# The causal mask of the max pass in attention: from VectorE to a bf16 product on TensorE

**Profiler page.** One profiled execution on the slowest core, in us unless ns is written; L12 is line 12 of the kernel. 1 busy time (PEld: TensorE's weight loads), 2 busy tenths in 40 slices (PEclk: granted clock), 3 DMA queues, 4 the chain that ended last, 5 costly groups with the idle time before them and its releaser, 6 DMA issues. The chain is left out here.

```text
span 3495.3 us, 54455 instructions
## 1 busy us (share of the span) xinstructions
PE 3083.8 (88%) x18906; PEld 2090.4 (60%) x18906; DVE 2156.1 (62%) x5507; ACT 1437.7 (41%) x3160; POOL 1233.2 (35%) x1265
## 2 busy tenths in 40 slices
PE   5639999689999999999999999999998689749998
PEld 3438888545565565565555555555653467648887
DVE  8876666476656656656666666566565234376665
ACT  5613333134434435435345344344344344413333
POOL 5437776222323222222323223223231243225554
PEclk8769999889999999999999999999998889879999
DMA  6433331544344443443533533523422455323331
GB/s 214 166 35 101 102 104 58 162 122 132 101 117 121 115 123 108 119 115 106 138 110 97 160 88 91 163 85 100 130 79 61 163 184 186 124 41 101 105 106 41
DMA packets 190376, 400.00 MB, mean 114 GB/s; under 512 B 42375, under 2 KB 51591, under 8 KB 190113
## 3 DMA queue, kind: packets, MB, share of 16 engines
q1 hardware_dynamic: 156544, 328.53, 32.8%
q0 software_dynamic: 32032, 67.47, 6.3%
q10 hardware_dynamic: 1536, 0.53, 0.1%
HBM read 267.27 MB, written 157.02 MB: 121 GB/s over the span
## 5 line engine op out<-in xcount | busy, mean ns | idle before, releaser
L1391 ACT ACTIVATE att_probs<-banks 128x512 f32<-128x512 f32 (+3 forms) x1536 | 676.2, 499 | 716.8 <-PE banks L1646 712.1
L1498 DVE CUSTOM_DVE_ANT_0 banks<-banks,att_hide_k 128x128 f32<-128x128 f32 (+3 forms) x1024 | 491.9, 501 | 445.8 <-PE banks L1616 443.2
L1616 PE MATMUL banks<-att_ks,att_qs 96*128 96x512 f32 (+3 forms) x1536 | 572.7, 408 | 50.5 <-DVE att_mxp L1498 35.9
L1646 PE MATMUL banks<-att_qs,att_ks 97*128 97x512 f32 (+3 forms) x1536 | 537.4, 381 | 48.7 <-DMA att_qs<-att_mrow 20.6
L1321 POOL TENSOR_SCALAR_AFFINE_SELECT att_probs<-att_probs 128x512 f32<-128x512 f32 x256 | 162.4, 634 | 1143.3 <-ACT att_probs L1391 1143.3
L1616 PEld LDWEIGHTS banks<-att_ks,att_qs 96*128 96x128 f32 x1536 | 291.7, 195 | 407.1 <-DVE att_mxp L1498 203.1
L1501 DVE TENSOR_REDUCE att_mxp<-banks 128x1 f32<-128x512 f32 x512 | 349.9, 683 | 92.3 <-PE banks L1616 92.0
L1646 PEld LDWEIGHTS banks<-att_qs,att_ks 97*128 97x128 f32 x1536 | 293.5, 197 | 158.5 <-ACT att_probs L1391 76.7
L1667 PE MATMUL banks<-att_probs,att_v 128*32 128x512 f32 (+3 forms) x3072 | 346.3, 524 | 0.0
L1667 PE MATMUL banks<-att_probs,att_ones 128*32 128x512 f32 (+3 forms) x3072 | 332.1, 505 | 0.0
L934 DVE SCALAR_TENSOR_TENSOR ffn_expert_hs<-banks,ffn_xg,ffn_expert_hc 128x128 f32<-128x128 f32 x364 | 111.3, 347 | 231.5 <-ACT ffn_expert_hc L895 231.3
(11 more groups left out here) (219 smaller groups left out, 5591.8 us busy)
## 6 DMA issues: line engine op xcount, KB each, us to landing
att_qs<-rope_tmp SPq DMA_DIRECT2D x96, 512.0 KB, 7.6
att_ks<-rope_tmp SPq DMA_DIRECT2D x96, 512.0 KB, 13.5
ffn_route_x<-x SPq DMA_DIRECT2D x32, 1024.0 KB, 6.5
att_wqk<-weight_parts SPq DMA_DIRECT2D x32, 1024.0 KB, 6.2
rope_tmp<-att_roped_hi SPq DMA_DIRECT2D x64, 512.0 KB, 3.0
rope_tmp<-att_ra SPq DMA_DIRECT2D x64, 512.0 KB, 3.0
att_xt<-x SPq DMA_DIRECT2D x16, 1024.0 KB, 9.4
att<-att_acc SPq DMA_DIRECT2D x64, 256.0 KB, 4.6
```

The source lines that it names most:

```text
L1391: nc.scalar.activation(probs[:, t % 2, h, first:QB], s_bank[n % RING][:, first:QB], ACT.Exp, scale=SCALE).then_inc(exp_done, 1)
L1498: nc.vector.tensor_tensor_reduce(out=bank, in0=bank, in1=hide_k[:, QB - (k1 - k0):], scale=1.0, scalar=-BIG, op0=ALU.add, op1=ALU.max, acc ...
L1616: nc.tensor.matmul(w_bank[c % RING][:, 0:k1 - k0], qs[0:3 * HD, u.g % 2, h, i * P:(i + 1) * P], ks[0:3 * HD, u.g % 2, h, k0:k1], start=Tru ...
L1646: nc.tensor.matmul(s_bank[n % RING][:, first:QB], ks[0:3 * HD + 1, u.g % 2, h, kt * P:(kt + 1) * P], qs[0:3 * HD + 1, u.g % 2, h, qb * QB ...
```

**Timings so far.**

| | before |
|---|---|
| median of 3 runs | 3485.44 us (3481.53 to 3488.32) |
| profiled execution | 3497.29 us, span 3495.3 us |
| busy over the span | PE 88%, PE weight loads 60%, DVE 62%, ACT 41%, POOL 35% |
| stretch 1600 to 2000 us (attention) | PE 384.16, PEld 219.02, DVE 260.36, ACT 175.45, POOL 115.79 us, granted clock 0.98 |
| masked maxima, L1498 | x1024 |
| plain maxima, L1501 | x512, 349.9 us, mean 683 ns |
| pieces on PE, L1616 | x1536, 572.7 us, mean 408 ns |
| scores on PE, L1646 | x1536, 537.4 us, mean 381 ns |

**Task.**

```python
def _L0_attn_ref(x, w_q, w_k, w_v, w_o):
    ...
    q = _apply_rope(q, cos, sin)          # 16 heads of 32, t = 1024
    k = _apply_rope(k, cos, sin)
    scores = jnp.einsum('bhqd,bhkd->bhqk', q, k) * scale
    causal = jnp.triu(jnp.ones((t, t), dtype=bool), k=1)
    scores = jnp.where(causal[None, None], -jnp.inf, scores)
    probs = jax.nn.softmax(scores, axis=-1)
    y = jnp.einsum('bhqk,bhkd->bhqd', probs, v)
    y = y.transpose(0, 2, 1, 3).reshape(b, t, c)
    return _bitlinear(y, w_o)

x = x + 0.5 * _L0_ffn_ref(_layernorm(x, axis=-1), L0_ffn_router_w, L0_ffn_Wa, L0_ffn_Wb)
x = x + _L0_attn_ref(_layernorm(x, axis=-1), L0_attn_w_q, L0_attn_w_k, L0_attn_w_v, L0_attn_w_o)
x = x + 0.5 * _L0_ffn_ref(_layernorm(x, axis=-1), L0_ffn_router_w, L0_ffn_Wa, L0_ffn_Wb)
```

**Change tried.** The mask shrinks to one 128 x 128 bf16 tile. For a piece on the diagonal TensorE first multiplies a bf16 identity with it into the last 128 columns of the bank, and the piece's product accumulates on top. VectorE takes plain maxima everywhere.

```diff
         ident = sb("ident", [P, P], F32)
-        hide_k = sb("hide_k", [P, QB], BF16)
+        ident_b = sb("ident_b", [P, P], BF16)
+        hide_k = sb("hide_k", [P, P], BF16)
...
-            nc.gpsimd.affine_select(out=hide_k[:, QB - P:], in_=hide_k[:, QB - P:], compare_op=ALU.is_ge, fill=-BIG, base=0,
+            nc.gpsimd.affine_select(out=hide_k[:], in_=hide_k[:], compare_op=ALU.is_ge, fill=-BIG, base=0,
                                     pattern=[[-1, P]], channel_multiplier=1).then_inc(consts_ready, 1)
...
-                if k1 == (i + 1) * P:
-
-                    nc.vector.tensor_tensor_reduce(out=bank, in0=bank, in1=hide_k[:, QB - (k1 - k0):], scale=1.0,
-                                                   scalar=-BIG, op0=ALU.add, op1=ALU.max, accum_out=out).then_inc(mx_read, 1)
-                else:
-                    nc.vector.tensor_reduce(out, bank, AX.X, ALU.max).then_inc(mx_read, 1)
+                nc.vector.tensor_reduce(out, bank, AX.X, ALU.max).then_inc(mx_read, 1)
...
                 if c >= RING:
                     pe.wait_ge(mx_read, u.at(NP, c - RING + 1))
-                nc.tensor.matmul(w_bank[c % RING][:, 0:k1 - k0], qs[0:3 * HD, u.g % 2, h, i * P:(i + 1) * P],
-                                 ks[0:3 * HD, u.g % 2, h, k0:k1], start=True, stop=True).then_inc(mx_filled, 1)
+                diag = k1 == (i + 1) * P
+                bank = w_bank[c % RING]
+                if diag:
+                    nc.tensor.matmul(bank[:, k1 - k0 - P:k1 - k0], ident_b[:], hide_k[:], start=True, stop=False,
+                                     skip_group_check=True)
+                nc.tensor.matmul(bank[:, 0:k1 - k0], qs[0:3 * HD, u.g % 2, h, i * P:(i + 1) * P],
+                                 ks[0:3 * HD, u.g % 2, h, k0:k1], start=not diag, stop=True,
+                                 skip_group_check=True).then_inc(mx_filled, 1)
```

More of the change, by code:

```diff
@@ L1295, in _ @@
             nc.gpsimd.memset(hide_k[:], 0.0).then_inc(zeroed, 1)
+            nc.gpsimd.memset(ident_b[:], 0.0).then_inc(zeroed, 1)
             nc.gpsimd.memset(ones[:], 1.0).then_inc(y_stored[0], 1)
             nc.gpsimd.memset(eps_col[:], LN_EPS).then_inc(y_stored[1], 1)
-            pool.wait_ge(zeroed, 2)
-            nc.gpsimd.affine_select(out=ident[:], in_=ident[:], compare_op=ALU.not_equal, fill=1.0, base=0,
-                                    pattern=[[-1, P]], channel_multiplier=1).then_inc(consts_ready, 1)
-            nc.gpsimd.affine_select(out=hide_k[:, QB - P:], in_=hide_k[:, QB - P:], compare_op=ALU.is_ge, fill=-BIG, base=0,
+            pool.wait_ge(zeroed, 3)
+            for tile in (ident, ident_b):
+                nc.gpsimd.affine_select(out=tile[:], in_=tile[:], compare_op=ALU.not_equal, fill=1.0, base=0,
+                                        pattern=[[-1, P]], channel_multiplier=1).then_inc(consts_ready, 1)
+            nc.gpsimd.affine_select(out=hide_k[:], in_=hide_k[:], compare_op=ALU.is_ge, fill=-BIG, base=0,
                                     pattern=[[-1, P]], channel_multiplier=1).then_inc(consts_ready, 1)
@@ L1428, in body @@
                         v_copy(u.b + 1, i)
-            act.wait_ge(consts_ready, 2)
+            act.wait_ge(consts_ready, 3)
             roots(0)
@@ L1707, in body @@
                         project_v(u.b + 1, i)
-            pe.wait_ge(consts_ready, 2)
+            pe.wait_ge(consts_ready, 3)
             for i in range(ST):
```

**After the run.** The edit cost 0.65% of the run time.

The changed kernel takes 3512.06 us (median, 3504.32 to 3512.75) beside 3486.71 us for the kernel before: ratio 1.0065, 95% interval 1.0045 to 1.0086. It is slower, by some 23 to 25 us. The two profiled executions lie closer, with spans of 3509.7 and 3495.3 us, because the profiled one of before lay above its median (3497.29 us). The clock is not what made the kernel slower: the mean granted clock was 0.935 in the changed kernel's profiled execution and 0.932 in that of before.

The account below looks back on a forecast made before the run. The prediction took TensorE to set the pace in attention, held at times by VectorE's bank reads; +55 us for products less some 40 us from VectorE made +15 us, so 3500 us, range 3440 to 3570.

Parts of the forecast that it names:

- The price of one product: TensorE, attention: a 128-column product and the load of the next weights take 0.11 us; 1,024 of them 113 us.
- Half of that price on the path: TensorE, attention steps: products issued before a wait for VectorE disappear in it; perhaps half stay on the path, +55 us.
- the first product of a step: TensorE, step start: stays on the path because VectorE starts later, as do products behind the last wait.
- VectorE's half: VectorE's max pass: accumulator reads gone and earlier bank releases on the path give back some 40 us.
- The accumulator read: VectorE, behind each masked maximum: the read of 142 ns goes, but it is mostly hidden.
- the earlier release of a bank: VectorE to TensorE: banks free up to 0.14 us sooner; only the one or two reads a step waits for count.
- The sum: Whole kernel: products +55 us, reads and earlier releases giving back some 40 us, together +15 us.
- The strongest way to the other side: Attention steps: bank releases bind almost everywhere, masks vanish in waits, releases come through whole; about 3440 us; faster given 0.33.

**Why the prediction was right in direction and range, and where its terms were off.**

The main cause: the masks cost TensorE time in the steps where TensorE hardly waits for VectorE. In 11 of the 12 steps of a unit TensorE alternates pieces of the max pass with scores; six of these steps are short, with two to four pieces, and five are full, with six. With the products placed only in the six short steps (384 of 1,024) the kernel took 3526.63 us, 0.92% more than before; with the 640 others alone it took 3484.68 us, 0.30% less. The first half outweighs the second, and the whole change measured +0.65%. The forecast of 3500 us, slower as the likeliest outcome, with a range of 3440 to 3570 us, holds the 3512.06 us.

**The price of one product (forecast 0.11 us, from a 128-column score and the load behind it): 0.12 us, the size right and one of its two reasons wrong.** Where a diagonal piece of 256 columns stands behind a score, it was followed by the next score after 0.121 us before; after the change the product is followed by the piece after 0.04 us and the piece by the score after 0.20 us (medians): 0.12 us more. Pieces of 128, 384 and 512 columns show the same 0.12 us. The forecast took the product's columns and the load behind it together. The columns are not the price: with a product of 16 columns instead of 128 the two distances stayed at 0.04 and 0.20 us. What is left is weight loading: the load of the piece's queries used to run under the score ahead of it, and now has only the short product over it. The kernel before shows what such a load costs without any product. Where a piece stands first behind a weighing, so that its load does not run under a score, the next score came 0.10 us later than behind a piece in mid-step, for each of the four widths (0.223 against 0.121 us with 256 columns). No run takes the load away alone, so this is a conclusion from these distances. A fixed price of a second, bf16 matmul into the same bank is a rival that no run tests; against it speaks that the first product behind a weighing, into the same bank as well, costs only 0.02 us. The changed kernel's trace shows the order, TensorE's loads in one step:

```profile
1602.52 0.10 PEld L1617 LDWEIGHTS banks<-att_hide_k,att_ident_b 128*128 128x128 bf16 x1 [0.27 <-issue]
1602.53 0.20 PEld L1619 LDWEIGHTS banks<-att_ks,att_qs 96*128 96x128 f32 x1
1602.65 0.19 PEld L1650 LDWEIGHTS banks<-att_qs,att_ks 97*128 97x128 f32 x1
```

The load of the queries comes at 1602.53, with the product's own start, and the next load only 0.12 us later. The Trainium skill, "TensorE: Matmul & The Clock Gate", section "LDWEIGHTS (loading the stationary operand)", puts the nanoseconds of a load at its columns divided by 1.2, whatever its rows; for 128 columns that makes an estimate of 107 ns. The 0.12 us here are near it. The same page of the Trainium skill, section "Weight-path perf modes — Fast Weight Load (FWL) and DoubleRow", says that a load of 128 weights that are not FP32 goes faster: about twice, as measured on trn2. The bf16 identity's load has a record of 98 ns beside 202 ns for the queries in the changed kernel, which agrees as far as records tell: the queries' record is longer than the 0.12 us to the next load.

**Half of that price on the path (forecast +55 us): nearly right as a sum, wrong in its place.** With the products added and VectorE's masked maxima kept, the kernel took 3542.1 us, 1.37% or some 47 us more; 31 us of that are found in the steps. The forecast treated all steps alike and had the first product of a step stay on the path. But the first one behind a weighing costs only 0.02 us, because the piece's load stood in the open there before the change as well. What decides is how full the step is. Three banks let three pieces go without a wait. In steps with six pieces TensorE comes to the fourth before VectorE has freed a bank, and the products are taken up by the waits: 620 of them cost 4.3 us. In steps with two to four pieces there is hardly a wait for VectorE, and 372 products cost 26.4 us, 0.07 us each. (These are the products within the steps of 31 units; 32 more stand ahead of the first unit.)

**VectorE's half (forecast -40 us): right in mechanism, twice too large.** With no mask on either engine the kernel took 3478.04 us beside 3495.97 us, 0.52% or 18 us less. The accumulator read was indeed hidden, as the prediction had read from the starts. Two terms were mis-sized. The forecast let a masked maximum lose 0.03 to 0.08 us of VectorE's time, though the 0.61 and 0.60 us that it had read give 0.01. In the traces of the kernel before and of the one with no mask, maxima that follow each other directly come 0.01 to 0.02 us sooner without the mask, at each of the four widths, some 14 us of VectorE's time over 1,024 pieces instead of 30 to 80 us. And the earlier release of a bank, allowed up to 0.14 us, the length of the read, came to 0.06 us in the step that was looked at (the fourth piece started 1.29 us after the first, in place of 1.35 us), once or so per full step, with little to give in the short ones. The gain per full step was 15 to 82 ns.

**The sum (forecast +15 us, measured +23 to +25 us):** +47 and -18 us, measured apart, stand where the forecast had +55 and -40 us. Both terms were too large, the gain more so, and the sum is as close as it is because the two errors cancel in part. The strongest way to the other side, that releases would come through whole and masks vanish in waits, comes true for the second part in the full steps: with products there alone the kernel gained 10 to 11 us.

Open: why the form with 16 columns measured 1.0108 while its steps agree with the changed kernel's to a few hundredths of a microsecond, and where some 12 of the 47 us of the loss with both masks come from, beyond the 31 us in the steps and an estimated 4 us of a lower granted clock (0.9325 in the mean against 0.9359; between runs of one kernel some 1.2 us go with each 0.001).

**What to carry to other kernels.**

Work moved from a waiting engine to a busy one is priced step by step, not by the mean: first find in each step which of the two the other waits for, and move it only there. Where work alternates over a ring of buffers, compare the number of items in a step with the depth of the ring; with about as many items as buffers there is hardly a wait, and most of the added work stays on the path (here 0.07 of 0.12 us a product). A tiny matmul between two large ones cost here about what an uncovered weight load costs, and making it narrower saved nothing; what may help, though no run tried it, is to place it where a load stands open anyway, as after a weighing here.

**What the runs showed of the hardware that was not expected.**

- The accumulator read of 142 ns runs beside the next maximum; a masked maximum of 512 columns and a plain one follow each other in 0.62 and 0.60 us, and the dependent load is released only 0.06 us earlier without the mask.
- A bf16 product of 16 columns and one of 128 delay what follows by the same 0.12 us, with records of 186 and 234 ns. The duration in the record of a short matmul does not tell its price here.
- A first product right after a weighing costs 0.02 us, one in mid-step 0.12 us. In the kernel before, a piece whose load follows a weighing delays the next score by 0.10 us more than one in mid-step, whatever its width.
